# Three weight GEMMs of a fused block by Strassen's scheme, with the normalised x transposed through DRAM

**Profiler page.** How to read it: one execution, slowest core, us unless ns; L and a number is a source line. 1 busy time by engine, 2 the same in 40 slices (tenths; PEclk the granted TensorE clock), 3 DMA queues, 4 the chain that set the end, 5 groups by cost and what they waited for, 6 DMA issues and landing times. The chain is left out here.

```text
span 1992.5 us, 46921 instructions
## 1 busy us (share of the span) xinstructions
PE 1912.3 (96%) x18846; PEld 1514.7 (76%) x18846; DVE 1053.3 (53%) x1813; ACT 706.5 (35%) x1145; POOL 443.8 (22%) x373
## 2 busy tenths in 40 slices
PE   8999999999998999999999899999799999999998
PEld 8988888888876777777776478888467777777787
DVE  6542322121125555555554566564678888884546
ACT  3221320111013444344344223333456676674211
POOL 0000000000002111111110333334456666651000
PEclk9999999999997999999999999999799999999999
DMA  6423544435277445445452445554754444532444
GB/s 227 147 107 127 169 148 156 148 104 198 86 278 283 165 192 220 170 193 217 166 199 76 165 169 190 189 189 162 219 168 138 145 144 147 152 112 105 144 144 141
DMA packets 171678, 328.74 MB, mean 165 GB/s; under 512 B 58320, under 2 KB 92752, under 8 KB 163344
## 3 DMA queue, kind: packets, MB, share of 16 engines
q1 hardware_dynamic: 169440, 326.05, 46.3%
q10 hardware_dynamic: 2096, 0.61, 0.1%
HBM read 200.25 MB, written 125.83 MB: 164 GB/s over the span
## 5 line engine op out<-in xcount | busy, mean ns | idle before, releaser
L1486 ACT ACTIVATE a_pt<-a_st_bank 128x1024 f32<-128x1024 f32 x128 | 131.2, 1025 | 267.3 <-PE a_st_bank L1535 267.3
L1831 POOL TENSOR_TENSOR a_sm<-a_sm,a_nmax 113x1024 f32<-113x1024 f32 x84 | 159.7, 1908 | 86.0 <-DVE a_nmax L1882 86.0
L1428 DVE TENSOR_REDUCE a_nmax<-a_s_bank 128x8 f32<-128x1024 f32 x122 | 149.2, 1223 | 12.8 <-PE a_s_bank L1523 6.3
L1398 POOL TENSOR_TENSOR wo_xin<-wo_xin,wo_gbias 128x1024 f32<-128x1024 f32 x16 | 38.1, 2382 | 362.1 <-DMA wo_xin<-in_x 362.1
L1876 DVE TENSOR_TENSOR a_sm<-a_s_bank,a_band 113x1024 f32<-113x1024 f32 x84 | 102.6, 1222 | 23.6 <-PE a_s_bank L2127 20.6
L227 PE MATMUL q_qb<-q_xt_hi,wq_hi 128*128 128x512 f32 (+1 forms) x320 | 111.6, 349 | 0.8 <-DVE wq_lo L169 0.8
L227 PE MATMUL q_qb<-q_xt_hi,wq_lo 128*128 128x512 f32 (+1 forms) x320 | 111.0, 347 | 0.0
L227 PE MATMUL q_qb<-q_xt_lo,wq_hi 128*128 128x512 f32 (+1 forms) x320 | 110.9, 347 | 0.0
L2127 PE MATMUL a_s_bank<-a_ks,a_qs 64*49 64x256 f32 x1344 | 96.2, 402 | 14.8 <-DVE a_sm L1876 8.8
L1228 PE MATMUL f_banks<-f_hi,f_xt_hi 128*128 128x512 f32 x256 | 105.7, 413 | 3.7 <-DVE f_x L1124 2.3
L1882 DVE TENSOR_REDUCE a_nmax<-a_sm 113x16 f32<-113x1024 f32 x84 | 102.5, 1220 | 2.9
(11 more groups left out here) (248 smaller groups left out, 4449.0 us busy)
## 6 DMA issues: line engine op xcount, KB each, us to landing
k<-raw SPq DMA_DIRECT2D x64, 256.0 KB, 2.5
a_qs<-q SPq DMA_DIRECT2D x16, 1024.0 KB, 5.5
a_ks<-k SPq DMA_DIRECT2D x16, 1024.0 KB, 7.4
a_vraw<-v SPq DMA_DIRECT2D x32, 304.0 KB
q_xin<-in_x SPq DMA_DIRECT2D x16, 512.0 KB, 4.5
q<-q_out_lo SPq DMA_DIRECT2D x32, 256.0 KB, 2.6
q<-q_out_hi SPq DMA_DIRECT2D x32, 256.0 KB, 2.7
kv_cin<-in_ctxT SPq DMA_DIRECT2D x16, 512.0 KB, 5.0
```

The source lines that it names most:

```text
L1398: pool.tensor_tensor(xin[:, k, :], xin[:, k, :], gbias[:], ALU.add).then_inc(based, 1)
L1428: dve.tensor_reduce(to, scores[:].rearrange("p b (h x) -> p b h x", h=4), X, ALU.max, negate=True).then_inc(maxed, 1)
L1486: act.activation(pt[:, s % 2], st_bank[:].rearrange("p b (h x) -> p (b h) x", h=4), ACT.Exp).then_inc(expd, 1)
L1831: pool.tensor_tensor(sm[live, k], sm[live, k], nmax[live, k, :].unsqueeze(2).to_broadcast([LIVE, 16, KEYS]), ALU.add).then_inc(shifted, 1)
```

**Starting point.**

| | us |
|---|---|
| median of 3 runs | 1994.83 |
| lowest and highest | 1990.39, 1995.27 |
| profiled execution, its own time | 1994.3 |
| its span in the trace | 1992.5 |

**Task.**

```python
def proj(x, W, bias):
    y = x @ W.T + bias
    y = y.reshape(b, s, H, dk, M)          # H = 16, dk = 16, M = 4
    return jnp.transpose(y, (0, 2, 1, 3, 4))
qh = proj(layernorm(x), Wq, bq); kh = proj(ctx, Wk, bk); vh = proj(ctx, Wv, bv)
def interfere(x):
    return x + 0.1 * amp[0] * jnp.einsum('bhsdi,hij->bhsdj', x, interference)
qh, kh, vh = interfere(qh), interfere(kh), interfere(vh)
# softmax attention, @ Wo.T + bo, gated residual; then a low-rank FFN,
# a windowed attention and a selected FFN, each with a gated residual
```

**Patch.** The two stages become one, `project`. It has 12 phases, four each for keys, queries and values; a phase covers 512 tokens and all 1024 features. Inputs, features and tokens are cut in two, and each phase is Strassen's scheme (Winograd's form): seven products, each with a weight block of 512 x 512 (sums S1 to S4 of blocks among them) and an operand block of 512 x 256 (sums T1 to T4 among them). The operand sums are made by VectorE and GpSimd, each operand is split by ScalarE and VectorE two products ahead, and the seven products are summed into four results in PSUM: some open a bank, others add to what a copy by ScalarE (or VectorE for values) put into one. Low parts of two of the four key and query results are made by GpSimd. Matmuls for keys and queries move 256 columns, those for values 512. The normalised x is turned by TensorE, stored to a DRAM tensor `xn0` in transposed form during the key phases and the early query phases, and loaded from it by block; the context is loaded once for the keys and again for the values. The order is keys, queries, values. In the attention stage the waits for late stores change, and a buffer moves.

The diff, cut to its core (`...` marks what is left out):

```diff
-def project_q(nc, e):
...
-def project_kv(nc, e):
...
+def project(nc, e):
+    PHASES, WEIGHTS = 12, 3
+    RING, HI_RING, COLS = 10, 3, 2 * P
...
+    keyed = lambda n: n < 8
+    weight = lambda n: n // 4
...
+    TURNS = (5, 7, 8, 10, 11, 13, 14, 15, 32, 33, 34, 35, 37, 38, 39, 41)
...
+        banks = ps("pj_banks", [P, 8, 512])
+        zb, wb, xb, fb = banks[:, 0:2, :], banks[:, 2:4, :], banks[:, 4:6, :], banks[:, 6:8, :]
+        bank_of = {0: zb, 1: zb, 2: wb, 3: zb, 4: xb, 5: wb, 6: xb}
...
+            def store_x(t):
+                sp.wait_ge(emptied, FILL["x", t] + 1)
+                rows = e.xn0.rearrange("(c p) t -> p c t", p=P)[:, :, t * P:(t + 1) * P]
+                sp.dma_start(rows, xturned[t % 4][:]).then_inc(x_out[t % 4], 16)
...
+            def load_block(n, i):
+                m = 7 * n + i
+                kh, th = {0: (0, 0), 1: (1, 0), 3: (0, 1), 5: (1, 1)}[i]
+                if m >= RING:
+                    sp.wait_ge(mm, product_done(m - RING))
...
+                if weight(n) == 1:
+                    for k in range(2):
+                        sp.wait_ge(x_out[2 * th + k], 16 * (v + 1))
+                whole = e.xn0 if weight(n) == 1 else e.i["ctxT"]
+                rows = whole.rearrange("(c p) t -> p c t", p=P)[:, 4 * kh:4 * kh + 4, first:first + COLS]
+                sp.dma_start(source(m)[:], rows).then_inc(block_in[i], 16)
...
+            def combine(n, which):                      # VectorE; T1 and T4 of later phases on GpSimd
+                o = {k: source(7 * n + k) for k in range(7)}
+                if which == "T3":
...
+                    dve.tensor_tensor(o[4][:], o[5][:], o[3][:], ALU.subtract).then_inc(combined["T3"], 1)
+                if which == "T2":
...
+                    dve.tensor_tensor(o[2][:], o[4][:], o[0][:], ALU.add).then_inc(combined["T2"], 1)
...
+            def operand_lo(m):
+                n, i = divmod(m, 7)
+                dve.wait_ge(hi_done, m + 1)
...
+                dve.tensor_tensor(low(m)[:], source(m)[:], chi[m % HI_RING][:].bitcast(F32), ALU.subtract).then_inc(lo_done, 1)
+
+            def weight_lo(w, i, h):
+                dve.wait_ge(w_hi, split_done(w, i, h))
...
+                dve.tensor_tensor(weight_half(wlo[i], h), weight_half(split_source(w, i), h),
+                                  weight_half(whi[i], h).bitcast(F32), ALU.subtract).then_inc(w_lo, 1)
...
+            for n in range(PHASES):                     # VectorE's order
+                w, v = n // 4, n % 4
+                for i in range(7):
+                    T = 7 * n + i
+                    if T:
+                        take(*divmod(T - 1, 7), 1)
+                    if T == 0:
+                        for which in ("T3", "T2", "T4"):
+                            combine(0, which)
+                        third_weight(0, 0)
+                        second_weight(0, 0)
+                        fourth_weight(0)
...
+                    if i == 4 and n + 1 < PHASES:
+                        combine(n + 1, "T3")
+                        combine(n + 1, "T2")
+                    for m in LOWS.get(T, (T + 2,)):
+                        if m < 7 * PHASES:
+                            operand_lo(m)
...
+                    if 2 <= T < 6:
+                        for h in range(2):
+                            weight_lo(0, T + 1, h)
...
+                    if v == 3 and w < 2:
+                        if i == 3:
+                            third_weight(w + 1, 0)
+                        if i == 4:
+                            third_weight(w + 1, 1)
+                        if i == 5:
+                            for h in range(2):
+                                second_weight(w + 1, h)
+                                weight_lo(w + 1, 0, h)
+                        if i == 6:
+                            for h in range(2):
+                                weight_lo(w + 1, 4, h)
+                    if v == 0 and w and i < 5:
+                        for h in range(2):
+                            weight_lo(w, (1, 2, 3, 5, 6)[i], h)
+                    for t, tick in enumerate(TURNS):
+                        if T == tick:
+                            normalise(t)
+                        if T == tick - 1:
+                            moments(t)
...
+                    take(n, i, 0)
...
+            def take(n, i, h):                          # ScalarE
+                qs = (2 * h, 2 * h + 1)
+                if i == 0 and keyed(n):
+                    act.wait_ge(mm, product_done(7 * n, h))
...
+                    for q in qs:
+                        a = act.activation(bank_block(wb, q), bank_block(zb, q), ACT.Identity, bias=first_bias(n, q))
+                    a.then_inc(copied_a, 1)
...
+            def product(n, i, h):                       # TensorE
+                m = 7 * n + i
+                pair = bank_of[i]
+                if h == 0:
+                    pe.wait_ge(lo_done, m + 1)
+                if n % 4 == 0:
+                    pe.wait_ge(w_lo, split_done(weight(n), i, h if keyed(n) else 1))
+                if i == 0 and n:
+                    pe.wait_ge(p5_out, 2 * n - 1 + h)
...
+                if i == 1:
+                    pe.wait_ge(copied_a, 2 * n + h + 1)
+                if i == 3:
+                    pe.wait_ge(c11_lo, 2 * n + h + 1)
+                if i == 4:
+                    pe.wait_ge(copied_b, 2 * n + h + 1)
+                if i == 6:
+                    pe.wait_ge(c22, 2 * n + h + 1)
+                opens = i in (0, 3)
+                if keyed(n):
+                    for q in (2 * h, 2 * h + 1):
+                        to = pair[:, h, (q % 2) * COLS:(q % 2 + 1) * COLS]
+                        for c in range(4):
+                            for x, y in ((0, 0), (0, 1), (1, 0)):
+                                a = pe.matmul(to, (whi, wlo)[x][i][:, c, q * P:(q + 1) * P],
+                                              (chi[m % HI_RING], low(m))[y][:, c, :], start=opens and q % 2 == c == x == y == 0,
+                                              stop=c == 3 and x == 1, skip_group_check=True)
+                else:
+                    for c in range(4):
+                        for y, x in ((0, 0), (0, 1), (1, 0)):
+                            a = pe.matmul(pair[:, h, :], (chi[m % HI_RING], low(m))[y][:, c, h * P:(h + 1) * P],
+                                          (whi, wlo)[x][i][:, c, :], start=opens and c == x == y == 0,
+                                          stop=c == 3 and y == 1, skip_group_check=True)
+                a.then_inc(mm, 1)
...
+            for r in range(4):                          # TensorE's order
+                fill(("w", 0, r))
...
+            for n in range(PHASES):
+                for i in range(7):
+                    T = 7 * n + i
...
+                    product(n, i, 0)
+                    for f in FILLS.get((T, 1), ()):
+                        fill(f)
...
+                    product(n, i, 1)
+                    for f in FILLS.get((T, 2), ()):
+                        fill(f)
```

More of the change, by code:

```diff
@@ L119, in begin @@
         eng.sem_inc(s, START)
[L122 to L173, removed]
 class LowRankWeight:
@@ L250, in start @@
         pool.wait_ge(self.root, 1)
[L252 to L256, removed]
     def pool_tile(self, pool, t, k):
@@ L294, in project_q @@
[L294 to L302, removed]
@@ L309, in project_q @@
-        unit_set = sem("su_unit_set"); unit_out = sem("su_unit_out")
-        block = ctx.enter_context(nc.Block())
[L311 to L320, removed]
-        rep = lambda a: a.partition_broadcast(P)
+        wsrc = [at(f"pj_wsrc{i}", LO_AT + 8192 * i, [P, 4, 512]) for i in range(7)]
@@ new lines, in project @@
+        wlo = [at(f"pj_wlo{i}", LO_AT + 8192 * i, [P, 4, 512], F32R) for i in range(7)]
+        whi = [at(f"pj_whi{i}", HI_AT + 8192 * i, [P, 4, 512], F32R) for i in range(7)]
+        early_rows = [at(f"pj_rows{k}", HI_AT + 8192 * (2 + k), [P, 2, D]) for k in range(3)]
+        src_at = [SRC_AT + 4096 * k for k in range(9)] + [18304]
+        src = [at(f"pj_src{k}", src_at[k], [P, 4, COLS]) for k in range(RING)]
+        clo = [at(f"pj_clo{k}", src_at[k], [P, 4, COLS], F32R) for k in range(RING)]
@@ new lines, in project @@
+        chi = [at(f"pj_chi{k}", 55424 + 4096 * k, [P, 4, COLS], F32R) for k in range(HI_RING)]
+        second_lo = at("pj_second_lo", 34944, [P, 4, COLS], F32R)
+        xin = [at(f"pj_xin{k}", 22656 + 4096 * k, [P, D]) for k in range(4)]
+        xturned = [at(f"pj_xturned{k}", 22656 + 4096 * k, [P, NC, P]) for k in range(4)]
+        a21, a22 = at("pj_a21", 22656, [P, 4, 512]), at("pj_a22", 30848, [P, 4, 512])
+        raw = at("pj_raw", 67712, [P, 2, D])
+        fold = at("pj_fold", 47232, [P, NC, P])
@@ new lines, in project @@
+        bvf, bvr = at("pj_bvf", 1920, [P, D]), at("pj_bvr", 39040, [P, NC, P])
+        place_of = {"A": 14208, "B": 43136, "D": 51328, "X0": 39040, "X1": 6016, "X2": 10112}
```

(219 more changed lines are left out.)

940 lines of the change are left out of this document (470 added, 470 removed).

**After the run.** New time over old: 1.0316, so slower.

The kernel became slower: 2057.03 us median of 4 runs (2049.67 to 2057.62) against 1992.61 us of before, a ratio of 1.0316 with a 95% interval of 1.0285 to 1.0346. The forecast was 1947 us, and its range ended at 1970.

A forecast was written before the change was run, and what follows sets the result against it. TensorE was taken to bound the kernel up to about 600 us. Net 49.8 - 18 + 10, said to be rounded down for transfer waits, was given as 40 to 50 us saved: 1947 us, range 1930 to 1970.

The forecast's parts named there:

- The matmul time: TensorE's key, query and value products: matmuls fall from 524.9 to 475.1 us, saving 49.8 us, all on the path.
- I expect no steady stall: In each product of 5.4 to 5.8 us, VectorE and ScalarE work together under half the time, so TensorE never steadily waits.
- 49.8 - 18 + 10: Product stage's net: 49.8 us matmul saving, less 18 us for weight sets, plus 10 us from an earlier first product.
- the waits on transfers of the transposed x: Product stage: waits for loads of transposed x, given no size of their own, only a rounding down of the net saving.
- the clock as full: Up to about 600 us, TensorE works through the products without a pause at the full granted clock.
- The durations of the other engines: In each product: VectorE's low part or sum 1.22 us, ScalarE's high part 1.06 us, GpSimd's sum 2.37 us.
- The start and the changes of weight: VectorE's 24 us of work per weight set costs 5 us at each of two changes, about 8 us at the first.
- The 10 us expected back at the start: First product needs half the weight rows, so begins near 20 us, not after about 31: some 10 us back.
- The other side of the forecast: ScalarE's and VectorE's in-order queues stall each of 84 products by 0.9 us, 76 us: about 2020 us; chance of slower 0.04.

**Why the prediction was wrong.**

- **The matmul time: right.** The forecast was that Strassen's scheme takes the products from 524.9 to 475.1 us. With the change, narrow matmuls follow each other by 0.12 us and wide ones by 0.23 us wherever nothing waits, and the second and third value phases, which have no stall, take 38.1 us each, as 7 products of 5.44 us do. The arithmetic saving of some 50 us was there.

- **"I expect no steady stall": this step failed.** The forecast let the other engines keep up with TensorE's products, and put the waits on transfers at nothing more than a rounding. The expectation was drawn from busy shares: VectorE and ScalarE have work for under half of each product's time, so they keep up. They were in fact busy for little over half of the stage, and TensorE still stood idle for 105.8 us of 670.9, where it was 15.6 of 607.5 before. Besides, the terms written down give 49.8 - 18 + 10 = 41.8 us saved, about 1953 us; the 1947 us take 47.8, so the waits on transfers of the transposed x were named, and the sum moved the other way. What was never priced is the time and the order in which SyncE issues transfers, and how much slack each engine's order leaves.

- **The main cause: operand blocks that come late, because they stand behind result stores in SyncE's in-order queue, and VectorE's order, which hands the delay on to TensorE.** A phase of keys has 40 stores at about 0.8 us of issuing each, some 32 us (126 us for the four phases), and the products of a phase take 40. The queue also stops at a store that isn't ready: for 25.0 us it stood before the store of the first turned x tile, while the DMA engines were 15% busy, and had the transfers behind it to make up. The ring of ten operand buffers lets the last block of the next phase be loaded only from the fourth product on, and it is needed in the fifth; at the largest stall it was issued 12.5 us after the block before it (133.2 for 120.8 us), behind ten stores, and 24 us after its buffer was free. VectorE stood 17.3 us before the sum that needs it, with the normalisation of an x tile, for which TensorE waited 24.2 us, three instructions further on. With the block loads issued by ScalarE, at the same bytes and values, the kernel took 2019.8 us for 2057.0. With the key and query stores packed into half as many transfers or fewer, of nearly the same bytes (they land at other addresses, so the attention works on permuted keys and queries), it took 2026.5 us, with the normalisation moved ahead of the sums 2033.8 us, and with all three 1985.2 us: 71.9 us back, more than the whole loss of 64.4 us, at the same number of matmuls and sums on every engine. The Trainium skill says in *DMA: Bandwidth & Descriptors*, section *Issuing engines are not separate DMA queues*, that starting transfers from several engines saves only the sequencer's time for initiating them, "which is usually small relative to the DMA itself". Here it was worth 37.2 us of 2057.0. The transfer itself gained little, since context loads took 4.6 us to land from ScalarE and 5.3 us from SyncE (medians); the moved loads no longer had stores, their issuing and their waits ahead of them. They also ran in another hardware queue of the profile, and what this alone is worth wasn't measured; the packed stores, with all loads left on SyncE, gave 30.5 us.

- **A stall costs more than its length.** The forecast took the clock as full. In the trace, after an idle time of TensorE of 24 us the narrow matmuls begin 0.21 us apart in place of 0.12: the granted clock is 0.50 from 145.3 to 149.6 us, its lower level of 1.2 GHz, and from 0 to 670.9 us its mean is 0.92, where it was 1.00 before. Some 150 narrow matmuls lie so, at 0.09 to 0.10 us extra: about 14 us. In the run with all three remedies there are some 70 of them, and the mean is 0.98.

- **The durations of the other engines: too low where they overlap.** The forecast used 1.22 us for each sum or low part of VectorE. It took 3.36 us when GpSimd made a sum at the same time, and GpSimd's own took 3.24 us in the mean for 2.37. The Trainium skill, *SBUF — State Buffer*, section *SBUF: two separate sides*, tells of a port pair that VectorE, when it reads two SBUF inputs, and GpSimd hold by turns for a whole instruction; the trace agrees: GpSimd's sum ran from 140.00 to 143.38 us, and VectorE's low part, under way since 141.10, ended 1.1 us after it, about its usual 1.22. With most of GpSimd's work in the stage left out (busy 57 us for 142) the kernel took 2023.8 us, one run; how much of these 33 us is this contention, and how much the stores' waits for GpSimd's results, stays open. It isn't the main cause: with the three remedies together the low part was no shorter (mean 1.60 us for 1.54), and the loss was gone all the same.

- **The start and the changes of weight: right in kind.** 18 us were charged for VectorE's weight work, and waits of 4.5, 7.0 and 7.3 us are found at the start and at the two changes; they also stay in the run with all remedies. The 10 us expected back at the start didn't come. Products begin at 23.9 us and not at 31, but the first four last until about 63 us, since the folds and the weight parts they need are made among them.

- **The other side of the forecast** was that the in-order queues of ScalarE and VectorE stall every product by 0.9 us, to about 2020 us. It was too mild and put the stalls in the wrong form: few and long, 6.1 to 24.2 us, at fixed places of a phase, and started in the queue that computes nothing. What still separates the run with all three remedies, 1985 us, from the forecast 1947 us are TensorE's 46.9 idle us in the stage, for 15.6 before, and its lower clock after them. The largest of these waits, 8.3 us, ends with VectorE's weight work; the next, 7.4 us, with VectorE's work on a value result, which stands behind weight parts in its list; the third, 7.3 us, with the folds at the start.

**What to carry to other kernels.**

When a change makes a stage shorter, count the transfers of each issuing queue against the new length, with their issuing time, and not only their bytes: 40 stores at 0.8 us are most of a 40 us phase. Ask at which store the queue itself will stand and wait. Then look at which load stands behind them, how many buffers let it be issued early, and what the engine that waits for it has further down its own list that others need sooner. A mean busy share under a half says nothing of either.

**What the runs showed that was not expected.**

- Two kinds of idle time looked like a fault of one engine: TensorE's waits ended with VectorE's normalisation of x (50.7 us in six waits), and leaving x out gave 64 us. Yet putting that normalisation first in VectorE's list gave only 23.3 us, and the block loads, which have nothing to do with x, gave 37.2 us when ScalarE issued them.
- Doubling the size of a store cost issuing time too: key stores of 120 and 256 KB took SyncE 0.79 us each in the mean, those of 512 KB 1.04 us. So 96 fewer key stores and 32 fewer query stores freed 63 us of SyncE's issuing (288.5 to 225.4 us in the stage, the sum of the queue's rows) and not the 99 us that 96 x 0.79 + 32 x 0.73 suggest.
- A queue that waits has its work to make up: for 32 us (59 to 91 us) SyncE issued little and the DMA engines were 15% busy, and then it issued for 43 us almost without a pause, at a DMA share of up to 1.06.
